# All silus of the running batches as one fused DVE operation each, none on POOL

## The diff under test

The silu of even j moves from POOL to DVE, as the same fused operation that the odd j have. On DVE it is put behind the second row maximum of the slot. The two POOL operations and their semaphores are gone; whoever waited for the silu of any row now waits for the DVE's count.

```diff
@@ silu_done
             if f == B - 1:
                 eng.wait_ge(silu_act, j + 1)
-            elif j in SILU_POOL:
-                wait(eng, silu_pool, f, SILU_POOL.index(j), len(SILU_POOL))
             else:
-                wait(eng, silu_dve, f, SILU_DVE.index(j), len(SILU_DVE))
+                wait(eng, silu_dve, f, j, NF)
@@ gpsimd
-            def silu(f, j):
-
-                wait(pool, tanh_done, f, j, NF)
-                th = tanh_of(j)
-                pool.tensor_tensor(th, th, Z[:, z_row(j), :], ALU.mult).then_inc(silu_step, 1)
-                wait(pool, silu_step, f, SILU_POOL.index(j), len(SILU_POOL))
-                pool.tensor_tensor(Z[:, z_row(j), :], Z[:, z_row(j), :], th, ALU.add).then_inc(silu_pool, 1)
@@ gpsimd, slot
-                if feed and 3 <= s <= 6:
-                    silu(b - 1, 2 * (s - 3))
@@ vector, slot
                 softmax_max(b, s, 1)
+                if feed and 3 <= s <= 6:
+                    silu(f, j - 2)
                 if feed and s == 6:
                     hidden_max(f, 0, 0)
```

More of the change, by code:

```diff
@@ L74, in flamingo_gated_block @@
     WIDEN = [0, 6, 1, 2, 7, 3, 4, 5]
-    SILU_POOL = [0, 2, 4, 6]
-    SILU_DVE = [1, 3, 5, 7]
     VO_ACT = [8, 9]
@@ L262, in flamingo_gated_block @@
         tanh_done = sem("tanh_done")
-        silu_step = sem("silu_step")
-        silu_pool = sem("silu_pool")
         silu_dve = sem("silu_dve")
```

## What the kernel has to compute

```python
x = x + jnp.tanh(g_xattn[0]) * xattn(_layernorm(x), ctx, ctx, ...)   # 4 batches x 1024 rows x 256, 16 heads, 77 keys
x = x + jnp.tanh(g_ffn[0]) * ffn(_layernorm(x), ...)

def ffn(x, w1, conv_w, conv_b, w2):
    h = bit_linear(x, w1)                       # 256 -> 1024, rows quantised to 8 bits, ternary weights
    h = depthwise_conv1d(h.transpose(0, 2, 1), conv_w, conv_b)   # 3 taps along the sequence
    h = jax.nn.silu(h.transpose(0, 2, 1))
    return bit_linear(h, w2)                    # needs max |h| of every row first
```

## The kernel as it stood

| what | before |
|---|---|
| time, median of 3 runs | 644.42 us (643.49 to 645.3) |
| profiled execution, its own time | 646.19 us |
| its span | 644.4 us |
| PE / DVE / ACT / POOL busy | 514.8 / 462.5 / 424.1 / 391.0 us |
| DVE silu, L1096, x12 | 29.5 us: nine from Z at 2644 ns, three from the arena at 1915 ns mean |
| POOL multiply L509 and add L511, x12 each | 28.4 and 37.8 us: 2363 and 3152 ns |
| DVE idle before its reductions L1112, for POOL's L511 | 1.8 us, one time |

### Its profile

The page is one execution under the profiler, slowest core; times in us unless marked ns, Lnnn a source line. Parts: engine busy times, 40 slices in busy tenths (PEclk is TensorE's granted clock), DMA queues, the critical chain, the costliest instruction groups (busy, mean ns, idle before and its releaser), DMA issues. The chain is left out here.

```text
span 644.4 us, 8962 instructions
## 1 busy us (share of the span) xinstructions
PE 514.8 (80%) x2663; PEld 426.1 (66%) x2663; DVE 462.5 (72%) x964; ACT 424.1 (66%) x1498; POOL 391.0 (61%) x394
## 2 busy tenths in 40 slices
PE   4978997899899988998998889989988975477045
PEld 3666876787687766876877668768866754254033
DVE  1264655545567989985777999868779898459956
ACT  1255766467787867789697776896987656548224
POOL 2042687746569888585588895866798866500021
PEclk9978999799999989998999999989999888699657
DMA  7600000000100010001100000011000000010002
GB/s 259 219 1 1 1 2 33 2 1 1 34 1 2 1 33 2 2 0 34 67 1 2 33 2 0 2 34 67 1 1 2 0 2 0 1 66 0 0 0 67
DMA packets 13097, 15.60 MB, mean 24 GB/s; under 512 B 1442, under 2 KB 12025, under 8 KB 13049
## 3 DMA queue, kind: packets, MB, share of 16 engines
q1 hardware_dynamic: 13049, 15.03, 6.9%
HBM read 10.83 MB, written 4.19 MB: 23 GB/s over the span
## 5 line engine op out<-in xcount | busy, mean ns | idle before, releaser
L696 ACT ACTIVATE E<-pS,smax 128x77 f32<-128x77 f32 x512 | 160.7, 353 | 18.2 <-DVE smax L1024 17.9
L1468 PE MATMUL pO<-vo_sb,pT_sb 128*128 128x256 f32 x640 | 156.8, 386 | 5.2 <-ACT pT_sb L653 5.2
L524 POOL TENSOR_TENSOR E<-E,srec 128x462 f32<-128x462 f32 (+1 forms) x96 | 86.4, 913 | 106.6 <-DVE srec L1029 105.6
L1468 PEld LDWEIGHTS pO<-vo_sb,pT_sb 128*128 128x128 f32 x640 | 118.4, 193 | 23.4 <-ACT pT_sb L653 8.4
L696 ACT ACTIVATION_READ_ACCUMULATOR E<-pS,smax 128x1 f32 x512 | 120.3, 236 | 0.0
L1455 PE MATMUL pS<-qk_hi,xT_hi 128*128 128x462 f32 (+1 forms) x192 | 77.5, 407 | 4.2 <-DVE xT_lo L976 3.7
L653 ACT ACTIVATE pT_sb<-pT 128x512 f32<-128x512 f32 (+1 forms) x96 | 52.3, 546 | 29.5 <-PE pT L1439 29.5
L1024 DVE TENSOR_REDUCE smax<-pS 128x6 f32<-128x462 f32 (+1 forms) x96 | 55.1, 576 | 20.9 <-PE pS L1455 20.8
L1493 PE MATMUL pH<-uT_hi,w1T 128*128 128x512 f32 x112 | 51.0, 455 | 23.4 <-DVE Z L1090 21.1
L1455 PE MATMUL pS<-qk_lo,xT_hi 128*128 128x462 f32 (+1 forms) x192 | 69.0, 363 | 0.0
L516 POOL TENSOR_TENSOR Z<-Z 128x1024 f32<-128x1024 f32 x8 | 26.7, 3359 | 65.5 <-ACT Z L752 65.5
(11 more groups left out here) (176 smaller groups left out, 1170.4 us busy)
## 6 DMA issues: line engine op xcount, KB each, us to landing
x_rows<-in_x SPq DMA_DIRECT2D x8, 512.0 KB, 3.5
out<-X SPq DMA_DIRECT2D x8, 512.0 KB, 2.9
Z<-in_L_xattn_Wk SPq DMA_DIRECT2D x1, 1024.0 KB, 5.7
Z<-in_L_xattn_Wv SPq DMA_DIRECT2D x1, 1024.0 KB, 7.1
Z<-in_L_xattn_Wq SPq DMA_DIRECT2D x1, 1024.0 KB, 9.3
wo_sb<-in_L_xattn_Wo SPq DMA_DIRECT2D x1, 1024.0 KB, 6.7
Z<-in_L_ffn_w SPq DMA_DIRECT2D x1, 1024.0 KB, 7.4
X<-in_L_ffn_w SPq DMA_DIRECT2D x1, 1024.0 KB, 9.7
```

The costliest lines, as they stand in the source:

```text
L524: pool.tensor_tensor(e, e, r, ALU.mult).then_inc(probs_ready, 1)
L696: last = nc.scalar.activation(E[:, t % 2, h * NK:(h + 1) * NK], pS[:, g, at:at + NK], ACT.Exp, bias=smax[:, t % 2, h:h + 1], accum_out=ssu ...
L1468: last = nc.tensor.matmul(pO[:, 0:D], pT_sb[:, k0 + k, :], vo_sb[:, k0 + k, :], start=(k0 + k == 0), stop=(k0 + k == NKT - 1))
```

## On the chip

The kernel now needs 1.7% less time.

The kernel after the change takes 633.90 us (median of 4 runs, 632.40 to 634.87), the kernel before 644.64 us (median of 4, 643.49 to 645.30). The ratio is 0.9833, 95% interval 0.9808 to 0.9858: 10.7 us faster, where 7 were forecast. The profiled execution took 632.4 us, its span is 630.6 us.

A forecast was written before the change was run, and what follows sets the result against it. DVE was taken to bound the twelve hidden-row slots, with TensorE waiting for its conv taps. Twelve slots giving 6 us plus 1 us from one reduction wait took 644.4 us to 637.4 us, range 633 to 643.

The forecast's parts named there:

- The 2.65 us are 1.1 us of work behind a wait for POOL's instruction: DVE's odd-row silu: 1.1 us of work behind 1.55 us of waiting for a lock that POOL's multiply holds.
- The added silu costs 0.95 us in a slot, as most of it falls into DVE's idle time: DVE's row statistics come 0.95 us later per slot, most of the added silu being hidden in 1.41 us of DVE idling.
- Net 0.5 us in each of twelve slots: In slots s = 3 to 6 of b = 1 to 3, conv taps come about 0.5 us earlier each, 6 us in all.
- One wait of the reductions for POOL, 1 us: A single 1.8 us wait of DVE's reductions for POOL's add goes away, of which 1 us is counted.

## Review

### Why the prediction was right, and where it fell short

The forecast was 637.4 us, 633 to 643; 633.9 us were measured. The main cause is as forecast: **while POOL's multiply of 2.4 us ran, DVE's silu of the odd row stood still, and DVE sets these slots.** With the change that silu went from 2.65 to 1.22 us, and TensorE's waits for DVE's conv taps, over 75 us of b = 1, from 6.2 to 4.1 us. With POOL made as busy as before on data that nobody needs, it went back to 2.65 us and the kernel to 665.4 us; with POOL's work lessened but the multiply left in its place, it stayed at 2.64 us and slots 3 and 4 at 14.5 and 15.0 us. Shortening the hold is not enough by itself: with POOL's silu instructions cut into quarters the odd silu took 1.70 us, but POOL finished the even rows too late, DVE's reductions waited for them for 13.0 us in all instead of 1.8, and the kernel took 644.5 us, as before (644.2). The gain needs both: the hold gone, and the even rows off POOL.

- *The 2.65 us are 1.1 us of work behind a wait for POOL's instruction.* Right. The freed operation takes 1.22 us, so that 1.43 us came back in a slot where 1.55 were counted. With POOL's instructions cut into quarters it took 1.70 us, which sharing of bandwidth would not give. The Trainium skill says the same in "SBUF — State Buffer", section "Who interferes with whom": a DVE instruction with two SBUF inputs and a GpSimd instruction that reads SBUF exclude each other, and the one that comes later is blocked for the whole instruction. This case's traces agree, in both directions: DVE's odd silu ended 1.1 us after POOL's multiply in all nine slots 3 to 5, and POOL's x1 addition (x_rows + y, which DVE's row statistics need) took 1.59 instead of 0.73 us behind the added silu. DVE's first conv tap, only one of whose two inputs lies in SBUF, was not held: it took 1.27 us beside POOL's add before the change, and takes 1.28 us after it.
- *The added silu costs 0.95 us in a slot, as most of it falls into DVE's idle time.* Right for slots 3 to 5. With the added silus left out they are 0.9, 0.9 and 1.0 us shorter, and the kernel takes 620.1 us. With the added silu put later, where it fills no idle time, the kernel took 635.4 us. In slot 6 it costs 1.5 us, 1.2 in the last batch.
- *Net 0.5 us in each of twelve slots.* Right for slots 3 and 4: 0.55 to 0.58 us in all six, 3.4 us (the prediction's own terms, 1.55 - 0.95, make 0.6 and not 0.5). Too small for slot 5 and wrong in kind for slot 6: this is the step that missed. I had read one slot and multiplied by twelve: slots 5 and 6 were counted with 3 us and the one wait with 1, and they gave 6.2. In slot 5 the gain was 1.0, 1.0 and 1.7 us. The added silu starts there when POOL's x1 addition is already running, so it does not hold it (0.74 us), and a second DVE operation was being held before: the negated row mean of 128x4 took 0.71 us beside POOL's add and takes 0.17 us now. The timeline of DVE in slot 5 of b = 1, before and then after:

```profile
234.81 0.71 DVE L1016 TENSOR_SCALAR minus_mean<-mv 128x4 f32<-128x4 f32 x1
```

```profile
229.38 0.17 DVE L1000 TENSOR_SCALAR minus_mean<-mv 128x4 f32<-128x4 f32 x1
```

  In slot 6 the change gave 1.1 us, took 0.6 us and gave 2.0 us in the three batches. After the change DVE does not idle there, so that the added operation costs 1.5 us in b = 1 and 2, and what POOL's silu had cost depended on when it came: in b = 1 the odd silu was held 1.4 us, and DVE had idled 1.2 us behind slow matmuls (see the clock below); in b = 2 the odd silu was held 0.2 us and an operation of 128x4 took 1.51 us, which takes 0.73 now; in b = 3 the odd silu was held 0.5 us and the reductions waited 1.8 us for POOL's add.
- *One wait of the reductions for POOL, 1 us.* Right as far as it goes; it is part of the 2.0 us of slot 6.
- *TensorE's clock.* The forecast had no term for it. Before the change TensorE waited 2.57 us for DVE in slot 5 of b = 1, and the granted clock then fell. PE's timeline there, before:

```profile
236.63 0.50 PE L1493 MATMUL pH<-uT_hi,w1T 128*128 128x512 f32 x1 [2.57 <-DVE Z L1090]
...
239.41 0.63 PE L1493 MATMUL pH<-uT_lo,w1T 128*128 128x512 f32 x1
239.84 0.63 PE L1493 MATMUL pH<-uT_hi,w1T 128*128 128x512 f32 x1
```

and after:

```profile
230.65 0.50 PE L1479 MATMUL pH<-uT_hi,w1T 128*128 128x512 f32 x1 [1.56 <-DVE Z L1074]
...
232.78 0.39 PE L1479 MATMUL pH<-uT_lo,w1T 128*128 128x512 f32 x1
233.01 0.39 PE L1479 MATMUL pH<-uT_hi,w1T 128*128 128x512 f32 x1
```

  The same matmul takes 0.63 or 0.39 us. The windows behind the waits, before (granted clock third from the end), for b = 1, 2 and 3:

```profile
238.60:242.00 3.40, 3.40 (x11) 2.77 (x10) 2.10 (x8) 1.17 (x3) 2.40 (x4) 0.58 0.00 0
...
371.00:375.00 4.00, 4.00 (x22) 3.46 (x22) 3.91 (x9) 2.98 (x4) 3.06 (x4) 1.00 0.02 4
...
501.30:505.00 3.70, 3.70 (x11) 2.93 (x11) 2.66 (x7) 0.97 (x2) 2.05 (x4) 0.60 0.00 0
```

  Two of the three stretches ran mostly at 1.2 GHz, the third, behind a wait just as long (2.55 us), at 2.4 GHz. In slots 5 and 6 the batch with the full clock took 31.3 us and b = 1, with the low one, 33.1; after the change both take 30.9 us. So these two slots gain 0.4 us in b = 2, with the full clock on both sides, and 1.8 us more in b = 1, where it had fallen. (b = 3 gains 3.7 us by the fallen clock and the 1.8 us wait together; they were not separated.) The change shortens the wait to 1.56 us and the fall in slot 5 is gone in all three batches; that this is by the shorter wait is likely. The same wait of slot 5 was 1.6 us with POOL's instructions cut into quarters, 1.7 with the added silu put later and 2.0 with POOL's addition left out, in three batches each, and the clock stayed at 1.00 in all nine stretches behind them. With POOL made busy it was 3.6 to 4.4 us, and the clock over the twelve slots was 0.89 to 0.95. The longest of the nine, with POOL's addition left out (PE's timeline, and the window behind it):

```profile
232.93 0.50 PE L1491 MATMUL pH<-uT_hi,w1T 128*128 128x512 f32 x1 [2.03 <-DVE Z L1088]
```

```profile
233.00:241.00 8.00, 8.00 (x44) 7.08 (x45) 7.92 (x18) 5.09 (x17) 6.70 (x10) 1.00 0.00 0
```

  But no run changed the wait of TensorE alone, and its length is not all: after the change the clock was 0.50 from 248.5 to 250.0 us, behind another of TensorE's waits, of 1.38 us, in slot 6 of b = 1.

By the two profiled executions, then, slots 3 and 4 give 3.4 us, slot 5 gives 3.7 and slot 6 2.5, the fallen clock among the last two: 9.6 us of the 10.7 between the medians. The other 1.1 us lie outside these slots, where the traces show no effect of the change, and are within what single runs differ by. One profile was taken of each kernel, and the one before is of a run that took 646.2 us against a median of 644.6, so how much of the median's gain is the clock's is not shown.

### What to carry to other kernels

On an operation of DVE with two SBUF inputs, compare its longest with its shortest duration, and look at what POOL ran just before it ended: if the end follows POOL's by a constant time, the 1.1 us of its own work here, the difference is a hold, and POOL's work costs DVE time even where nobody waits for POOL. Moving such work onto DVE can leave DVE's busy time unchanged (462.5 and 463.0 us here), while cutting POOL's instructions into quarters moved the wait from the hold to the data and gained nothing (644.5 against 644.2 us). So the rows that DVE needs have to come off POOL together with the hold. And read every slot that differs, not one times twelve: 6.2 of the 9.6 us came from slots 5 and 6, and the slot that had been read was slot 4.

### What was not expected of the hardware

Operations of a few elements are held as well: a DVE scalar operation on 128x4 took 0.71 us beside POOL's add (once 1.51 us) and 0.17 us without it. And the granted TensorE clock fell behind two of three waits that are alike within 0.02 us (2.57, 2.55, 2.57 us), and two batches of identical code differed by 1.8 us over the two slots behind it.
